# Two products instead of one in each group of a graph network's first layer, and edge counts spread over later passes

## The chip, the cores and the metric

The kernel runs on one core of a Trainium2 chip. A core has TensorE (matrix products, PE in the profile), VectorE (DVE), ScalarE (ACT), GpSimd (POOL) and SyncE (SP), each with its own queue of instructions, and they wait for one another by semaphores. SyncE only issues transfers; GpSimd issues the indirect ones (gathers and scatters by a list of indices). The metric is the device time of one execution in microseconds (us), the median of several runs.

## The reference

Four graph layers run one after the other on the same 3125 nodes of 64 features and 103125 edges (sorted by their target node), each with a residual and a layer norm:

```
x = _layernorm(x + _L0_gnn_ref(x, edge_index, edge_attr_16, ...))   # first layer
x = _layernorm(x + _L1_gnn_ref(x, edge_index, ...))                 # four attention passes, 8 heads
x = _layernorm(x + _L2_gnn_ref(x, ..., src, dst, edge_type_4))      # five gated steps, 4 edge types
x = _layernorm(x + _L3_gnn_ref(x, ..., edge_weight1, src, dst, edge_type_16))
```

The first layer is what the change touches most:

```
e = edge_attr @ We + be
msg = jax.nn.relu(x[src] + e)
aggr = jax.ops.segment_sum(msg, dst, num_segments=x.shape[0])
h = jax.nn.gelu((x + aggr) @ W1 + b1, approximate=False)
return h @ W2 + b2
```

The second layer's attention pass gathers the rows of the source nodes, forms a softmax over the edges of each target node, and sums the weighted rows per target. The third layer sums over edges of each type; the kernel does this by matrices that hold, for a target, a source and a type, how many edges there are. These counts are computed ahead of that layer, beside the first two.

## The kernel before, in words

Edges are cut into 806 tiles of 128. The first layer works on 62 groups (`NG`) of 13 tiles (`K`); an attention pass on 51 groups (`NGR`) of 16 tiles (`KG`). The passes are called a, b, c and d; in the code they are `layer` 0 to 3.

One group `gi` of the first layer goes through the engines like this:

- GpSimd gathers the source rows of a tile with one indirect transfer each (`gpsimd_gather`, L486) into one of seven buffers (`gb0`). Ahead of tiles 0 and 7 of a group it waits (`eam`) until TensorE has read that buffer seven groups before.
- From group 6 on (`FIRST`), the last tile of a group (`PG = 1`) isn't gathered. TensorE turns its source numbers into a row (`tensor_src_rows`, L684), VectorE compares this row with the node numbers and gets a 0/1 matrix of 25 blocks (`vector_node_hot`, L665, two operations of 2688 and 512 elements a partition), TensorE multiplies it with a table of the nodes' features, split into three bf16 parts (`tensor_node_rows`, L696, 25 products, signal `rows_mm`), and VectorE adds the three parts into the group's buffer (`vector_node_rows`, L673).
- TensorE multiplies the edge attributes (L745) and adds the rows by a product with the identity (L751, signals `eam`), ScalarE applies relu (L733), TensorE forms the sums over target nodes by products with VectorE's one-hot of the targets (L494, L505) in four chunks of 4, 4, 4 and 1 tiles, and VectorE adds each chunk into the result (`vector_add_windows`, L471), waiting for each chunk's signal (`mm`). Three banks hold the chunks, so the fourth chunk's product waits for the first chunk's add.

The order on each engine is written out by hand. On VectorE a group is: one-hot, counts, sometimes segment marks, the 0/1 matrix of group gi+3, the reduce of group gi+2, the adds. On TensorE: source numbers of gi+3, L745, L751, the node products of gi+2, the chunks of L505:

```
for gi in range(NG):
    ...
    t.wait_ge(arrived_l0[q].sem, arrivals_l0(gi))
    if by_products(gi):
        t.wait_ge(rows_made.sem, gi - FIRST + 1)
    ...
    if by_products(gi + 2):
        tensor_node_rows(gi + 2)
    ...
    tensor_products(gi, mb[b], oh0, 65, o_l0, added_l0, 3)
```

The counts: an edge's key is made of its target, source and type. For each tile one operation of VectorE compares the 128 keys of the tile with a row of 512 keys (four tiles, loaded to all 128 partitions by SyncE) and sums the hits; GpSimd later scatters the sums into a table in HBM. Before the change the first layer counts every second tile (`vector_multiplicity`, L339, 403 tiles, rows of 1792 KB for two groups), and pass c the others (`vector_odd_counts`, L1021, 403 tiles, rows of 2048 KB). In a pass, VectorE's order per group is: the edge weights (L1276 to L1288, behind a wait for the maximum and the softmax of this group), the preparation of the next group (L1246, L1238, L1256 to L1269), then the counts.

Of the kernel before, what the change touches and what calls it, by code (L numbers as in the profile page):

```python
# [37 lines left out]
PG, FIRST = 1, 6  # L38
# [21 lines left out]
def build(nc, I, out):  # L60
    with ExitStack() as ctx:
# [82 lines left out]
        cmul = arena[:, 10816:10816 + NT // 2]  # L144
        cval = arena[:, 18306:18306 + 403].bitcast(FP16)
        keyT = arena[:, 10010:10010 + NT]
# [5 lines left out]
        krow = [ACC[:, ACW + KR * 128 * j:ACW + KR * 128 * (j + 1)] for j in range(2)]  # L152
        zero = arena[:, 14950:15750].bitcast(FP16)
        types_in, key_out = dsig("types_in"), dsig("key_out")
        krow_in = [dsig("krow0_in"), dsig("krow1_in")]
# [3 lines left out]
        counted_ready, odd_ready = sig("counts_ready"), sig("odd_counts_ready")  # L159
# [55 lines left out]
        def vector_prep():  # L215
            v.memset(ones[:, :], 1.0).then_inc(*V.one())
            v.memset(onec[:, :], 1.0).then_inc(*V.one())
            v.memset(ACC[:, 0:8 * SL], 0.0).then_inc(*V.one())
            v.memset(ACC[:, 8 * SL:8 * SL + 8 * NTP], -BIG).then_inc(*V.one())
# [93 lines left out]
        def sync_keys():  # L313
            s.dma_start(et4, I["et4T"][:, :]).then_inc(*types_in.one())
            s.dma_start(et4S, I["et4S"][:, :]).then_inc(*types_in.one())
            s.wait_ge(*mark["keys"])
            s.dma_start(key_d, sf).then_inc(*key_out.one())
            s.wait_ge(*mark["zeros"])
            s.dma_start(flag_d.rearrange("(p j) o -> p (j o)", p=128), ACC[:, 4096:4160]).then_inc(*flag0.one())

        count0, unit0 = ps[5][:, 0:128], ps[5][:, 128:129]
        S0 = ACW + 2 * KR * 128
        spare0 = [ACC[:, S0 + 2080 + 512 * j:S0 + 2080 + 512 * (j + 1)] for j in range(4)]

        def first_key(p):

            return 2 * K * p // 4 * 4

        def vector_multiplicity(gi):

            p = gi // 2
            if gi % 2 == 0:
                v.wait_ge(krow_in[p % 2].sem, 16 * (p // 2 + 1))
            v.wait_ge(*V.now())
            for c in range(gi * K + gi * K % 2, (gi + 1) * K, 2):
                q = c // 4 * 4 - first_key(p)
                row = krow[p % 2][:, 128 * q:128 * q + 512]
                hits = row if c % 4 else spare0[c // 4 % 4]
                count = v.scalar_tensor_tensor(out=hits, in0=row, scalar=keyT[:, c:c + 1], in1=unit0.to_broadcast([128, 512]),  # L339
                                               op0=ALU.is_equal, op1=ALU.mult, accum_out=cmul[:, c // 2:c // 2 + 1])  # L340
            count.then_inc(*V.one())
            mark["cmul", gi] = V.now()


# [34 lines left out]

        def sync_multiplicity(gi):  # L380
            p = gi // 2
            if gi == 0:
                s.wait_ge(*key_out.now())
                s.wait_ge(*flag0.now())
                s.wait_ge(*mark["cidx"])
            if gi % 2 == 0:
                if p >= 2:
                    s.wait_ge(*mark["cmul", 2 * p - 3])
                row = key_d.rearrange("p j -> (p j)")[128 * first_key(p):128 * (first_key(p) + KR)]
                s.dma_start(krow[p % 2], row.partition_broadcast(128)).then_inc(*krow_in[p % 2].one())  # L390
                if p < NS2:
                    s.dma_start(cnt4[p][:, 0:2 * HALF * 128].rearrange("p (r c) -> p r c", r=8),
                                zero.unsqueeze(1).to_broadcast([128, 8, 1600])).then_inc(*filled.one())
# [34 lines left out]
        def sync_prep():  # L428
# [11 lines left out]
                        ACC[:, 8 * SL:8 * SL + NTP * 8]).then_inc(*zeroed.one())  # L440
# [172 lines left out]
        hotT = [pool[:, 1600 * j:1600 * j + 1600].bitcast(FP16).rearrange("p (b e) -> p b e", e=128) for j in range(PG)]  # L613
        NODES = ((0, 21, ACC[:, 14624:15968]), (21, 4, arena[:, 9600:9856]))
        nodes = [(b0, n, x.bitcast(FP16).rearrange("p (b e) -> p b e", e=128)) for b0, n, x in NODES]
        src16, ident16 = wl[:, 768:1171].bitcast(FP16), wl[:, 1180:1244].bitcast(FP16)
        mid_node = wl[:, 1250:1251]
        rows_out = ps[3][:, 0:192 * PG]
# [13 lines left out]
        def vector_node_table(step):  # L632
# [12 lines left out]
            elif step == 1:  # L645
                v.tensor_copy(x3[:, :, 1, :], xrest).then_inc(*V.one())
                for b0, n, x in nodes:
                    v.tensor_scalar(x, iota[:, b0:b0 + n].unsqueeze(2).to_broadcast([128, n, 128]), 128.0, mid_node,
                                    ALU.mult, ALU.add).then_inc(*V.one())
# [6 lines left out]
        def vector_node_hot(u):  # L656

            for j in range(PG):
# [5 lines left out]
                for b0, n, x in nodes:  # L664
# [22 lines left out]
        def tensor_node_rows(u):  # L687
# [12 lines left out]
        def vector_l0():  # L700
# [8 lines left out]
            v.memset(unit0, 1.0).then_inc(*V.one())  # L709
# [57 lines left out]
        def sync_l0():  # L767
            s.wait_ge(*mark["l0_ready"])
            s.wait_ge(*zeroed.now())
            for gi in range(NG):  # L770
# [4 lines left out]
                sync_multiplicity(gi)  # L775
# [24 lines left out]
        def vector_l0_end():  # L800
# [11 lines left out]
            v.tensor_copy(cval[:, ::2], cmul).then_inc(*counted_ready.one())  # L812
# [74 lines left out]
        def gpsimd_flags():  # L887
# [6 lines left out]
            g.wait_ge(*counted_ready.now())  # L894
# [30 lines left out]
        frs, grs, nrow = (ACC[0:1, SPL * j:SPL * (j + 1)] for j in (2, 3, 4))  # L925
# [57 lines left out]
        KT = 2 * KG  # L983
        odd_row = [ACC[:, 2 * SPL + 128 * KT * j:2 * SPL + 128 * KT * (j + 1)] for j in range(2)]
        o_k = 2 * SPL + 256 * KT
        odd_key, odd_low = ACC[:, o_k:o_k + NT], ACC[:, o_k + 2 * NT:o_k + 3 * NT].bitcast(I32)
        odd_type, odd_mul = ACC[:, o_k + NT:o_k + 2 * NT].bitcast(I32), ACC[:, o_k + 3 * NT:o_k + 3 * NT + NT // 2]
        odd_unit = ps[7][:, 256:257]
        spare1 = [pool[:, 13000 + 512 * j:13000 + 512 * (j + 1)] for j in range(4)]
        odd_type_in, odd_in = dsig("odd_types_in"), [dsig("odd_keys0_in"), dsig("odd_keys1_in")]  # L990

        def sync_odd_keys(j):
            if j == 0:
                s.dma_start(odd_type, I["et4T"][:, :]).then_inc(*odd_type_in.one())
            if j >= 2:
                s.wait_ge(*mark["odd", j - 2])
            n = min(KT, NTP - KT * j)
            row = key_d.rearrange("p j -> (p j)")[128 * KT * j:128 * (KT * j + n)]
            s.dma_start(odd_row[j % 2][:, 0:128 * n], row.partition_broadcast(128)).then_inc(*odd_in[j % 2].one())

        def vector_odd_keys():
# [1355 lines left out]
```

## Time and profile before

| | |
|---|---|
| Median of 3 runs | 10123.56 us (10121.13 to 10127.07) |
| The profiled execution's own time | 10109.63 us |
| Its span, first to last instruction | 10108.2 us |
| Busy: TensorE, VectorE, ScalarE, GpSimd | 59%, 41%, 22%, 55% of the span |
| Mean granted TensorE clock | 0.745 of full speed |
| First layer, from the first one-hot to the last | 76.4 to 1203.7 us |
| Gathers of passes a, b, c | 1358 to 2533, 2772 to 3958, 4205 to 5379 us |

The profile is of one execution. It names instructions by their line (L471), the tiles that they write and read, and the engine. For idle time it gives a releaser, the event that ended it; "issue" is time in which the engine waited for nothing that the profile shows, "remote" is a releaser that the profile does not show as an instruction of this core. All windows below are in us from the start of the span.

### The profile page before, as it was taken

How to read it: one execution, taken by the hardware profiler on the slowest of the kernel's cores; microseconds unless marked ns; L12 is line 12 of the kernel's file. 1: busy time of each engine (PE TensorE's matmuls, PEld its weight loads, DVE VectorE, ACT ScalarE, POOL GpSimd, SP SyncE). 2: the span in 40 equal slices, each digit the busy share in tenths (PEclk: the TensorE clock that was granted, in tenths of full speed). 3: DMA queues.
4: the chain of work that ended last, by engine and by line, in shares of the span. 5: the costliest groups of instructions: out<-in, count | busy, mean ns of one | idle time of the engine just before them, and what ended most of it. 6: DMA issues, size and time to landing. Idle time of an engine off the chain costs nothing.

```text
span 10108.2 us, 114467 instructions
## 1 busy us (share of the span) xinstructions
PE 5999.6 (59%) x41103; PEld 5229.1 (52%) x41103; DVE 4169.0 (41%) x8605; ACT 2219.2 (22%) x5853; POOL 5538.2 (55%) x5774
## 2 busy tenths in 40 slices
PE   3666635554456666455554577777619999933333
PEld 2444424444346665344444467677419999922222
DVE  6666723333334444255554445544302222223223
ACT  0000012222123333022221244444101111111111
POOL 7666366666566665666666666666570000046665
PEclk7777756667577877566666799999559999965555
DMA  5555152222133332133331555555018888821111
GB/s 166 181 176 174 63 45 54 54 54 53 25 97 98 98 99 68 47 103 96 101 99 32 145 154 152 154 153 151 6 43 339 339 339 332 306 69 23 23 24 22
DMA packets 438987, 1202.24 MB, mean 119 GB/s; under 512 B 160833, under 2 KB 234434, under 8 KB 397778
## 3 DMA queue, kind: packets, MB, share of 16 engines
q1 hardware_dynamic: 203188, 707.03, 20.1%
q0 software_dynamic: 235232, 487.88, 19.3%
q8 instruction: 327, 5.36, 0.2%
q14 instruction: 240, 1.97, 0.1%
HBM read 1071.01 MB, written 120.95 MB: 118 GB/s over the span
## 4 chain that ended last, share of the span: by engine, by line
PE 32%; another core or an unknown queue 29%; DVE 15%; issue 11%; ACT 6%; POOL 3%; DVEq 1%; DMA 1%; ACTq 1%; SPq 0%
PE ps L1388 14%; PE ps L2052 10%; ACT ACC L1346 5%; DVE ACC L471 4%; POOL pool L1415 3%; DVE ACC L339 2%; PE ps L1665 2%; DVE pool L494 1%; DVE pool L1288 1%; DVE pool L1238 1%; DVE pool L665 1%; DVEq L454 1%; DVEq L471 1%; PE ps L1653 1%
## 5 line engine op out<-in xcount | busy, mean ns | idle before, releaser
L1388 PE MATMUL ps<-pool 128*106 128x128 f32 (+2 forms) x19344 | 2988.4, 320 | 1004.9 <-issue 463.9
L1388 PEld LDWEIGHTS ps<-pool 128*106 128x106 f32 (+2 forms) x19344 | 2779.8, 196 | 1201.5 <-issue 720.2
L1346 ACT ACTIVATE ACC<-ps 72x256 f32 (+1 forms) x2418 | 1010.2, 418 | 2559.4 <-remote 1772.9
L486 POOL DMA_INDIRECT ACC<-t,ACC x416 | 392.5, 944 | 1537.0 <-DVE ps L1929 1335.5
L872 POOL DMA_INDIRECT cnt_d<-pool x806 | 823.7, 1022 | 487.1 <-issue 239.6
L1415 POOL DMA_INDIRECT pool<-d_h,srcT_s x806 | 768.3, 953 | 466.6 <-PE ps L1388 233.6
L1415 POOL DMA_INDIRECT pool<-a_h,srcT_s x806 | 779.7, 967 | 396.0 <-issue 224.9
L1415 POOL DMA_INDIRECT pool<-b_h,srcT_s x806 | 762.9, 947 | 423.6 <-issue 209.7
L1415 POOL DMA_INDIRECT pool<-c_h,srcT_s x806 | 763.7, 948 | 411.1 <-issue 224.8
L471 DVE TENSOR_TENSOR ACC<-ACC,ps 65x128 f32 (+1 forms) x1612 | 454.1, 282 | 1216.5 <-remote 911.2
L505 PE MATMUL ps<-pool 128*65 128x128 f32 (+1 forms) x2392 | 457.3, 356 | 815.5 <-issue 430.4
L1288 DVE TENSOR_TENSOR pool<-pool,ps 128x1024 f32<-128x1024 f32 (+1 forms) x807 | 928.2, 1213 | 0.0
L505 PEld LDWEIGHTS ps<-pool 128*65 128x65 f32 (+1 forms) x2392 | 380.4, 186 | 884.3 <-issue 476.0
L2052 PE MATMUL ps<-pool,ACC 128*128 128x192 bf16 x8600 | 754.7, 247 | 0.0
L2052 PEld LDWEIGHTS ps<-pool,ACC 128*128 128x128 f16 x8600 | 714.5, 98 | 33.3 <-issue 16.7
L486 POOL DMA_INDIRECT ACC<-i_x,srcT_s x545 | 529.0, 971 | 288.0 <-issue 154.2
L1342 ACT ACTIVATE ACC<-ps 106x512 f32 x806 | 482.6, 599 | 836.0 <-PE ps L1388 597.3
L1256 DVE TENSOR_TENSOR_SCAN pool<-pool,small,ps 128x128 f32<-128x128 f32 (+1 forms) x204 | 97.6, 479 | 1316.2 <-remote 1030.3
L1276 DVE TENSOR_TENSOR ps<-ps,wsT 128x128 f32<-128x128 f32 (+1 forms) x204 | 60.5, 296 | 1157.1 <-remote 727.4
L1377 PE MATMUL ps<-ident,pool 128*128 128x128 f32 (+1 forms) x204 | 83.1, 407 | 746.4 <-ACT pool L1320 665.4
L1238 DVE TENSOR_TENSOR pool<-ps,rel 128x1024 f32<-128x1024 f32 x404 | 486.6, 1215 | 17.5 <-remote 15.9
L486 POOL DMA_INDIRECT pool<-t,ACC x390 | 367.9, 943 | 183.5 <-issue 114.0
(325 smaller groups left out, 7078.0 us busy)
## 6 DMA issues: line engine op xcount, KB each, us to landing
ACC<-cnt_d SPq DMA_DIRECT2D x172, 1600.0 KB
pool<-cnt_d SPq DMA_DIRECT2D x88, 1600.0 KB
cnt_d<-pool SPq DMA_DIRECT2D x26, 3200.0 KB
ACC<-key_d SPq DMA_DIRECT2D x31, 1792.0 KB
ACC<-key_d SPq DMA_DIRECT2D x25, 2048.0 KB
pool<-seg_d SPq DMA_DIRECT2D x100, 129.0 KB
cnt_d<-pool POOLq DMA_INDIRECT x806
pool<-a_h,srcT_s POOLq DMA_INDIRECT x806
```

The costliest lines, as they stand in the source:

```text
L339: count = v.scalar_tensor_tensor(out=hits, in0=row, scalar=keyT[:, c:c + 1], in1=unit0.to_broadcast([128, 512]), op0=ALU.is_equal, op1=ALU ...
L471: add = v.tensor_tensor(out=win, in0=win, in1=ps[bk][0:FA, 128 * i:128 * i + 128], op=ALU.add)
L486: g.indirect_dma_start(out=gb[b][:, k, :], out_offset=None, in_=table, in_offset=bass.IndirectOffsetOnAxis(ap=idx[:, c:c + 1], axis=0)).th ...
L505: mm = t.matmul(ps[u % banks][0:FA, 128 * i:128 * i + 128], msg[:, k0 + i, :], oh[b][:, k0 + i, :], start=True, stop=True)
L872: g.indirect_dma_start(out=cnt_d, out_offset=bass.IndirectOffsetOnAxis(ap=cidx[:, c:c + 1], axis=0), in_=cval[:, c:c + 1], in_offset=None) ...
L1238: v.tensor_tensor(out=ohr[:, k:k + n, :], in0=count.unsqueeze(1).to_broadcast([128, n, 128]), in1=rel[:, c:c + n].unsqueeze(2).to_broadcas ...
L1288: product = v.tensor_tensor(out=gv, in0=gv, in1=wk[:, q:q + n_, :].unsqueeze(3).to_broadcast([128, n_, 8, C]), op=ALU.mult)
L1342: a.activation(win[:, 0:4, bass.ds(reg, 128)], pl[0].rearrange("p (i c) -> p i c", c=128), ACT.Copy)
L1346: a.activation(win[:, 0:NPL, bass.ds(reg, 128)], pl[0].rearrange("p (i c) -> p i c", c=128), ACT.Copy).then_inc(*(tile_out if last else A) ...
L1388: mm = t.matmul(o, gbr[:, tile % RT, M * i:M * i + M], oh, start=True, stop=True)
L1415: g.indirect_dma_start(out=gbr[:, c % RT, 0:RW], out_offset=None, in_=ht, in_offset=bass.IndirectOffsetOnAxis(ap=srcT[:, c:c + 1], axis=0) ...
L2052: mm = t.matmul(ps[b % 2][:, 0:192], ring[u % NR][:, i, :], table[:, sb_, q, :, :].rearrange("p k f -> p (k f)"), start=(j == 0), stop=(j ...
```

## The change

- `PG` goes from 1 to 2: from group 6 on, two tiles of a group are made by products and 11 are gathered. Both 0/1 matrices are made by one operation of 3200 elements a partition; TensorE sends a `rows_mm` signal after each of the two sets of 25 products; the reduce reads both.
- The counts are split in another way, over quads (four tiles): the first layer counts 62 tiles (one per group), pass a 102 (two per group), pass b 478 (8 or 12 per group), pass c 164 (2 or 4 per group). The rows of keys are loaded accordingly, 256 KB at a time in the first layer.
- The operation that counts writes its hits as fp16, and keys and sums lie elsewhere in memory; pass c no longer makes its own keys. The scatters wait for the counts of each stage where they reach them.

```
-PG, FIRST = 1, 6
+PG, FIRST = 2, 6
+Q_A, Q_B = 31, 82
...
+        COUNTED = {"l0": (0, Q_A, (0, 2)), "a": (Q_A, Q_B - Q_A, (0, 2)), "b": (Q_B, NQ - Q_B, (0, 1, 2, 3)), "c": (0, Q_B, (1, 3))}
...
+        def quads_of(name, gi):
+            q0, n, _ = COUNTED[name]
+            return range(q0 + n * gi // NGR, q0 + n * (gi + 1) // NGR)
+
+        def vector_tile_counts(name, q, row, which, unit):
+
+            hits = count_hits[name].bitcast(FP16).rearrange("p (j c) -> p j c", c=512)
+            v.wait_ge(*V.now())
+            for j, k in enumerate(which):
+                c = 4 * q + k
+                if c < NT:
+                    count = v.scalar_tensor_tensor(out=hits[:, j, :], in0=row, scalar=keyT[:, c:c + 1],
+                                                   in1=unit.to_broadcast([128, 512]), op0=ALU.is_equal, op1=ALU.mult,
+                                                   accum_out=cmul[:, c:c + 1])
+            count.then_inc(*V.one())
...
+        def vector_counts_l0(gi):
+            q = gi // 2
             if gi % 2 == 0:
-                v.wait_ge(krow_in[p % 2].sem, 16 * (p // 2 + 1))
...
+                v.wait_ge(rows_in[q % 2].sem, 16 * (q // 2 + 1))
+            vector_tile_counts("l0", q, count_rows["l0"][q % 2], (gi % 2 * 2,), onec[:, 0:1])
+            mark["counts", "l0", gi] = V.now()
...
-                for b0, n, x in nodes:
-                    made = v.tensor_tensor(out=hotT[j][:, b0:b0 + n, :],
-                                           in0=src_row[:, j, :].unsqueeze(1).to_broadcast([128, n, 128]),
-                                           in1=x, op=ALU.is_equal)
-                made.then_inc(*hot_made.one())
+                v.tensor_tensor(out=hotT[j], in0=src_row[:, j, :].unsqueeze(1).to_broadcast([128, NB, 128]), in1=nodes,
+                                op=ALU.is_equal).then_inc(*hot_made.one())
...
-            v.tensor_reduce(out=gb0[u % GB0][:, K - PG:K, :], in_=rows_out.rearrange("p (t k f) -> p t f k", t=PG, k=3),
+            v.tensor_reduce(out=gb0[u % GB0][:, K - PG:K, :], in_=ps[3][:, 0:384].rearrange("p (t k f) -> p t f k", t=2, k=3),
...
-                    mm = t.matmul(rows_out[:, 192 * j:192 * j + 192], hotT[j][:, b, :],
+                    mm = t.matmul(rows_out[j], hotT[j][:, b, :],
...
-                vector_multiplicity(gi)
+                vector_counts_l0(gi)
...
-                    g.wait_ge(*odd_ready.now())
+                if i in (0, 2 * Q_A, 2 * Q_B, NT // 2):
+                    g.wait_ge(counts_ready.sem, (0, 2 * Q_A, 2 * Q_B, NT // 2).index(i) + 1)
...
-                    if layer == 2:
-                        vector_odd_counts(gi)
+                    if layer < 3:
+                        vector_counts(name, gi, r0)
```

`vector_counts` does for the passes what `vector_counts_l0` does for the first layer: it waits for the row of a pair of groups, and counts the quads of one group with `vector_tile_counts`.

## Rows read from the trace of the kernel before

**Rows 1.** Stretches: first layer, passes a, b, c; busy us of each engine.

```profile
276.00:1126.00 850.00, 538.82 (x2820) 393.11 (x2820) 568.85 (x1435) 45.48 (x94) 532.02 (x562) 0.78 0.52 169
1358.00:2533.00 1175.00, 582.92 (x3267) 519.38 (x3268) 403.44 (x804) 300.13 (x810) 779.03 (x806) 0.69 0.23 54
2772.00:3958.00 1186.00, 752.93 (x4769) 701.18 (x4770) 477.69 (x781) 383.66 (x809) 762.41 (x807) 0.77 0.36 98
4205.00:5379.00 1174.00, 613.64 (x3254) 539.79 (x3255) 630.08 (x1460) 299.02 (x809) 763.24 (x806) 0.68 0.34 100
```

**Rows 2.** One-hots of the first layer (L494) from 276 to 1126 us.

```profile
L494 DVE TENSOR_TENSOR pool<-ps,rel x48: 1879/1880/1892, 276.2 to 1125.9; 128x1664 f32<-128x1664 f32 x48
```

**Rows 3.** Timeline of GpSimd: start, us, instruction [idle before, its releaser].

```profile
327.78 0.94 POOL L486 DMA_INDIRECT ACC<-i_x,srcT_s  x1 [3.74 <-PE ps L751]
...
1054.06 0.94 POOL L486 DMA_INDIRECT ACC<-i_x,srcT_s  x1 [4.89 <-PE ps L751]
...
1071.62 0.94 POOL L486 DMA_INDIRECT ACC<-i_x,srcT_s  x1 [2.88 <-remote]
...
1106.66 0.94 POOL L486 DMA_INDIRECT pool<-i_x,srcT_s  x1 [2.85 <-PE ps L751]
...
1120.38 0.94 POOL L486 DMA_INDIRECT pool<-i_x,srcT_s  x1 [0.30 <-issue]
```

**Rows 4.** Timeline of VectorE.

```profile
344.34 1.53 DVE L471 TENSOR_TENSOR ACC<-ACC,ps 65x128 f32 x4 [6.30 <-remote]
...
1069.82 1.53 DVE L471 TENSOR_TENSOR ACC<-ACC,ps 65x128 f32 x4 [6.89 <-remote]
...
1108.31 1.88 DVE L494 TENSOR_TENSOR pool<-ps,rel 128x1664 f32<-128x1664 f32 x1
...
1110.11 0.73 DVE L339 SCALAR_TENSOR_TENSOR ACC<-ACC,pool,ps 128x512 f32<-128x512 f32 x1
...
1114.79 1.55 DVE L665 TENSOR_TENSOR pool<-ps,ACC 128x2688 f16<-128x2688 f16 x1
...
1116.26 0.41 DVE L665 TENSOR_TENSOR pool<-ps,pool 128x512 f16<-128x512 f16 x1
...
1116.86 1.53 DVE L471 TENSOR_TENSOR ACC<-ACC,ps 65x128 f32 x4
...
1118.58 1.53 DVE L471 TENSOR_TENSOR ACC<-ACC,ps 65x128 f32 x4 [0.20 <-DVE ACC L471]
...
1123.95 1.53 DVE L471 TENSOR_TENSOR ACC<-ACC,ps 65x128 f32 x4 [3.84 <-remote]
...
1125.88 1.88 DVE L494 TENSOR_TENSOR pool<-ps,rel 128x1664 f32<-128x1664 f32 x1
...
1139.22 1.88 DVE L494 TENSOR_TENSOR pool<-ps,rel 128x1664 f32<-128x1664 f32 x1
```

**Rows 5.** Timeline of TensorE beside the same group.

```profile
1110.25 2.83 PE L505 MATMUL ps<-pool 128*65 128x128 f32 x24 [2.14 <-DVE pool L494]
...
1118.44 0.69 PE L505 MATMUL ps<-pool 128*65 128x128 f32 x2 [5.35 <-DVE ACC L471]
...
1121.90 1.78 PE L751 MATMUL ps<-pool,ident 128*128 128x448 f32 x4
...
1123.52 2.23 PE L696 MATMUL ps<-pool 128*128 128x192 bf16 x25
```

**Rows 6.** VectorE's waits, 276 to 1126 us: total us, times, longest.

```profile
DVE ACC L471 <- remote: 197.3, 53, 7.0
```

**Rows 7.** Groups by line, 276 to 1126 us: busy us, mean ns, idle before.

```profile
L339 DVE SCALAR_TENSOR_TENSOR ACC<-ACC,pool,ps 128x512 f32<-128x512 f32 x306 | 207.7, 739 | 0.0
```

**Rows 8.** VectorE by line, 2900 to 3900 (b), 4300 to 5300 us (c).

```profile
L1276 DVE TENSOR_TENSOR ps<-ps,wsT 128x128 f32<-128x128 f32 x42 | 12.6, 300 | 307.9 <-remote 176.1 <-PE ps L1377 129.1 <-issue 2.7
...
L1021 DVE SCALAR_TENSOR_TENSOR ACC<-ACC,ps 128x512 f32<-128x512 f32 x172 | 127.8, 743 | 0.0
L1276 DVE TENSOR_TENSOR ps<-ps,wsT 128x128 f32<-128x128 f32 x43 | 12.8, 298 | 193.0 <-issue 90.0 <-remote 80.0 <-PE ps L1377 23.0
```

More of the change, by code:

```diff
@@ L318, in sync_keys @@
             s.wait_ge(*mark["zeros"])
[L319 to L331, printed above, removed]
-            if gi % 2 == 0:
-                v.wait_ge(krow_in[p % 2].sem, 16 * (p // 2 + 1))
[L334 to L342, printed above, removed]
+            s.dma_start(flag_d.rearrange("(p j) o -> p (j o)", p=128), ACC[:, ACW + 8 * NTP:ACW + 8 * NTP + 64]).then_inc(*flag0.one())
@@ new lines, in sync_count_rows_l0 @@
+        def sync_count_rows_l0(gi):
+            q = gi // 2
+            if gi == 0:
+                s.wait_ge(*key_out.now())
+                s.wait_ge(*flag0.now())
+                s.wait_ge(*mark["cidx"])
+            if gi % 2 == 0:
+                if q >= 2:
+                    s.wait_ge(*mark["counts", "l0", 2 * q - 3])
+                row = key_rows[512 * q:512 * q + 512]
+                s.dma_start(count_rows["l0"][q % 2], row.partition_broadcast(128)).then_inc(*rows_in[q % 2].one())
+                if q < NS2:
+                    s.dma_start(cnt4[q][:, 0:2 * HALF * 128].rearrange("p (r c) -> p r c", r=8),
+                                zero.unsqueeze(1).to_broadcast([128, 8, 1600])).then_inc(*filled.one())
@@ L989, in build @@
[L989 to L999, printed above, removed]
@@ L1012, in vector_odd_counts @@
-        def vector_odd_counts(gi):
-            j, (c0, n) = gi // 2, GR[gi]
-            if gi % 2 == 0:
-                v.wait_ge(odd_in[j % 2].sem, 16 * (j // 2 + 1))
-            v.wait_ge(*V.now())
-            for c in range(c0 + 1, c0 + n, 2):
-                q = c // 4 * 4 - KT * j
-                row = odd_row[j % 2][:, 128 * q:128 * q + 512]
-                hits = row if c % 4 == 3 else spare1[c // 4 % 4]
-                count = v.scalar_tensor_tensor(out=hits, in0=row, scalar=odd_key[:, c:c + 1], in1=odd_unit.to_broadcast([128, 512]),
-                                               op0=ALU.is_equal, op1=ALU.mult, accum_out=odd_mul[:, c // 2:c // 2 + 1])
-            count.then_inc(*V.one())
-            mark["odd", j] = V.now()
+        count_unit = ps[7][:, 256:257]
@@ new lines, in pair_quads, with sync_count_rows, vector_counts @@
+        def pair_quads(name, p):
+            return range(quads_of(name, 2 * p)[0], quads_of(name, min(2 * p + 1, NGR - 1))[-1] + 1)
+        def sync_count_rows(name, p):
+            if p >= 2:
+                s.wait_ge(*mark["counts", name, 2 * p - 3])
+            q = pair_quads(name, p)
+            s.dma_start(count_rows[name][p % 2][:, 0:512 * len(q)],
+                        key_rows[512 * q[0]:512 * (q[-1] + 1)].partition_broadcast(128)).then_inc(*rows_in[p % 2].one())
+        def vector_counts(name, gi, r0):
+            p = gi // 2
+            if gi % 2 == 0:
+                v.wait_ge(rows_in[p % 2].sem, r0[p % 2] + 16 * (p // 2 + 1))
+            for q in quads_of(name, gi):
+                k = 512 * (q - pair_quads(name, p)[0])
+                vector_tile_counts(name, q, count_rows[name][p % 2][:, k:k + 512], COUNTED[name][2], count_unit)
+            mark["counts", name, gi] = V.now()
@@ L1025, in vector_odd_counts @@
             if gi == NGR - 1:
-                v.wait_ge(*V.now())
-                v.tensor_copy(cval[:, 1::2], odd_mul).then_inc(*odd_ready.one())
+                vector_counts_done(name)
         def vector_quad_slots(gi):
@@ L1303, in vector_pass @@
                 vector_edge_prepare(0)
[L1304 to L1305 removed]
+                if layer < 3:
+                    v.memset(count_unit, 1.0).then_inc(*V.one())
+                    r0 = [x.sent for x in rows_in]
                 for gi in range(NGR):
```

87 lines of the change are left out of this document (33 added, 54 removed).

## The prediction

> **What bounds the kernel now.** I read the table of stretches first, then the first layer's own timelines, engine by engine. In the first layer's steady stretch no engine is full: of 850 us GpSimd is busy 532, VectorE 569, TensorE 539 [rows 1]. So the reader should look for what passes the turn from one engine to the next. One group of 13 tiles takes (1125.9 - 276.2)/47 = 18.08 us [rows 2].
>
> GpSimd gathers in bursts of 12. From the first to the last start of one burst are 11 steps in 1120.38 - 1106.66 = 13.72 us, so 1.247 us a gather and 14.97 us a burst; then it waits 2.85 us for TensorE's read of a buffer (L751) [rows 3]. That gives 14.97 + 2.85 - 0.30 (the usual step is in the wait) = 17.5 us, a little under the mean period. Most bursts start like that, or like the one at 1071.62 after 2.88 us. Some start later: idle over 3.3 us ahead of them, 15 times in this stretch, the first at 327.78, the last at 1054.06 [rows 3]. With 32 periods of 17.5 us the other 15 take (849.7 - 560)/15 = 19.3 us.
>
> Now the same group on the other engines. TensorE finishes the first three chunks of products (L505, 24 of them) at 1110.25 + 2.83 = 1113.08 [rows 5]. VectorE adds the first chunk at 1116.86 and the second at 1118.58, both without a wait, but the third only at 1123.95, after 3.84 us put down to "remote" [rows 4]. Its product had been done for 10.9 us. GpSimd's last gather ended at 1120.38 + 0.94 = 1121.32, and the add starts 2.6 us later. The waits sum says that this is the rule: 53 such waits in the stretch, 197.3 us [rows 6]. I read it so: while GpSimd issues gathers, a signal that TensorE sends comes through late, the first few of a burst do come through, and the rest come when the burst has drained. In a late burst it is already the second chunk that is held: 6.89 us until 1069.82, after the burst that began at 1054.06 [rows 3, 4]. I count this in 13 of the 15 late bursts (first at 344.34, last at 1069.82) and in 4 of the other 32. After GpSimd's last gather, the period is 1139.22 - 1125.88 = 13.3 us [rows 4], and no add waits for a signal.
>
> **The change, part by part.**
> *Gathers.* 56 groups (6 to 61) lose one gather each: 56 x 1.247 = 69.8 us of GpSimd. If GpSimd sets the pace, a group falls to 17.5 - 1.25 = 16.3 us.
>
> *VectorE in the first layer.* It loses 306/47 = 6.5 counts a group [rows 7] at (1114.79 - 1110.11)/7 = 0.67 us each [rows 4], and keeps one: -3.7 us. It gains a second compare of the 0/1 matrix. Both compares now have 3200 elements a partition; from 1.55 us for 2688 and 0.41 for 512 [rows 4] I estimate 1.82 us each, so +1.7 us, and +0.2 us for a reduce of twice the size. VectorE's own work goes from 13.3 to about 11.5 us and stays under any period named here.
>
> *TensorE.* 25 more products take 2.23 us [rows 5] where it waits for VectorE anyway (products end 1113.08, the next start 1118.44). They send one more signal, and it stands ahead of that of the group's first chunk. This is the term on which I decide. VectorE's second compare of the next group and the reduce wait for it, the adds are queued behind them, the next group's sums over its rows (L751) wait for the last chunk, and GpSimd for those. The first chunk now takes the place in the order of signals that the second has had.
>
> A held first chunk would cost: from the first gather to the add 1123.95 - 1106.66 = 17.3, less one gather 16.0 us; its four adds until the last chunk's product 1118.44 - 1116.86 = 1.6; from there to the end of L751 (1121.90 + 1.78) - 1118.44 = 5.2 [rows 3 to 5]. Sum 22.9 us. Not held: 16.3 us. The two make today's 18.08 us when a share of (18.08 - 16.3)/6.6 = 0.27 of the groups is held. Today the second chunk is held in 17 of 47 = 0.36. But a held group ends long after its burst, so the next burst is a late one, and in late bursts 13 of 15 = 0.87 are held. From a burst on time, 4 of 32 = 0.13 are held; of the rest about half come late, because a first chunk that comes between 8.3 us (VectorE's earliest: 1.7 us to the one-hot and 6.6 us of work) and 11.9 us (1118.58 - 1106.66, where the second is added now) ends L751 at 15.1 to 18.7 us, around 16.3. With these odds a late burst follows a late one nearly always, and the held share comes to 0.8. I take 0.65, between 0.36 and 0.8 and nearer the upper end, as no row shows how the order works out with two matrices: 0.65 x 22.9 + 0.35 x 16.3 = 20.6 us, +2.5 us a group. It applies to the groups that have products and a burst beside them, some 50: **+125 us**. The bounds are -62 us (below) and 4.8 x 50 = +240 us.
>
> The Trainium skill speaks to this price: by "TensorE: Matmul & The Clock Gate", section "The cost: per-tile semaphore tail", each further signal of a run of products adds some 26 ns. By that page the added signals cost 56 x 0.026 = 1.5 us, and the time would be the first rival's. The rows here show a signal 10.9 us late beside gathers, so I go by them.
>
> *Counts.* Pass a gets 2 a group, 2 x 0.67 = 1.3 us; pass b 8 in 33 groups and 12 in 18, 5.4 or 8.0 us; pass c falls from 2 x 172/43 = 8 (its row stands for two that differ in the tile written) to 3.2 a group. They stand at the end of VectorE's group, ahead of its wait for the softmax (L1276). That wait is 307.9/42 = 7.3 us a group in pass b, and was 193.0/43 = 4.5 in pass c with 5.4 us of counts [rows 8]. So the cover in b holds for 8 counts, and falls short by 0.7 us on the mean with 12. Pass c, with its counts, needed 1174 us for its gathers, pass a without any 1175 [rows 1]: what lies in the wait costs nearly nothing. Bounds for b: 0, and 18 groups x 4 us = 72 us if the waits that are shorter than the mean decide; I take +12 us, near the cheap end as pass c is the nearest row. For c I take back 4 us and for a nothing (the least it could be; if its cover were gone it would be 51 x 1.3 = 66 us).
>
> *Key rows, memory moves, waits.* The rows of keys shrink from 31 x 1792 KB to 31 x 256 KB in the first layer and are spread over the passes; SyncE's queue there gets waits on VectorE's counts like those pass c had, behind which only the next rows and lists stand. The scatters that use counts of a and b come after those passes. I cost these at 0; without cover a late row would stall VectorE once in two groups.
>
> **Sum.** 10109.6 (the profiled execution; its span is 10108.2) + 125 + 12 - 4 = 10243 us. The runs' median is 13.9 us over the profiled one, so in its terms about **10257 us**.
>
> **Rivals.**
> 1. *Gathers alone count: faster.* The second signal comes through with the first, as the first two chunks' do in the group shown. Then -69.8 us, and with 8 us for passes and longer chains -62: 10048, or 10062 in terms of the median. For it: bursts on time hold only 4 of 32 second chunks, and VectorE reaches its adds earlier than now. Against it: the 15 late bursts. It decides when under a quarter of the groups is held.
> 2. *Given back: no change.* The held share settles at 0.2 to 0.3, and the gather's 1.25 us goes into longer waits: 10110 to 10130.
> 3. *Pass b's VectorE becomes the bound.* Priced above: up to +72 us on either case. With rival 1 it ends at 10134, no gain.
> 4. *Locked.* Every burst late, every first chunk held: +240 us, 10370.
> That the change does not do what it says, fewer gathers, I see no way for.
>
> **How the numbers follow.** The forecast (some held, rival 4 included) has 0.55, rival 1 0.33, rival 2 0.10, the rest 0.02; rival 3 shifts some of rival 1 to rival 2. A difference under 0.2% (20 us) could not be told from none here. So faster 0.35, same 0.10, slower 0.55. The likeliest case's own range is 10150 to 10385. As both signs hold much of the chance, the range runs from rival 1, somewhat better, to the locked case: 10045 to 10385.
>
> **What would show it.** If I am right: GpSimd's bursts of 11 with waits of 5 to 9 us between them, VectorE's wait of several us named "remote" ahead of the first chunk of a group (today none in the group shown), a period of 20 us or more between one-hots. If rival 1: bursts 16.3 us apart, and the long wait still ahead of the second or third chunk. For rival 3: the wait before L1276 in pass b gone, and its gathers longer than 1186 us. I am wrong if the first chunk still passes, since then every other term is small.

## The result: 1.3% slower, and the profile after

The changed kernel takes 10250.6 us (median of 6 runs, 10236.1 to 10278.8), the kernel before 10123.9 us (6 runs, 10109.6 to 10133.3): a ratio of 1.0129, 95% interval 1.0114 to 1.0145. The profiled execution after took 10273.1 us (span 10271.9), near the top of its runs, while that of before (10109.6) was the lowest of its own. So the two traces differ by 163.7 us and the medians by 126.7.

The table of stretches after, first layer and passes a, b, c, beside [rows 1]; each pass's stretch runs from its first gather to its last. The columns are the length, then busy us and count of TensorE, its weight loads, VectorE, ScalarE and GpSimd, then the granted TensorE clock, the DMA share and GB/s:

```profile
276.00:1126.00 850.00, 518.41 (x3443) 388.81 (x3443) 419.13 (x780) 40.89 (x80) 431.16 (x443) 0.76 0.34 113
1508.00:2684.00 1176.00, 592.25 (x3271) 518.48 (x3271) 472.22 (x999) 300.35 (x810) 778.14 (x807) 0.69 0.26 66
2930.00:4119.00 1189.00, 745.92 (x4762) 702.54 (x4763) 782.49 (x1679) 384.06 (x810) 763.74 (x806) 0.78 0.43 124
4376.00:5550.00 1174.00, 596.14 (x3271) 515.38 (x3272) 478.69 (x997) 299.21 (x810) 764.64 (x807) 0.70 0.27 72
```

The passes are as long as before (1175, 1186 and 1174 us then), with more of VectorE's work in a and b and less in c. Pass a starts at 1508 instead of 1358 us, so 150 of the 163.7 us are in the first layer. There every engine is less busy than before in the same 850 us, GpSimd 431 instead of 532, VectorE 419 instead of 569: the groups wait more. Their period, from VectorE's one-hots:

```profile
L511 DVE TENSOR_TENSOR pool<-ps,rel x48: 1879/1880/1891, 266.5 to 1266.8; 128x1664 f32<-128x1664 f32 x48
```

That is (1266.8 - 266.5)/47 = 21.28 us, 18.08 before [rows 2]. Where it goes shows in one group, on three engines. First GpSimd, whose first gathers of three bursts follow each other here:

```profile
1112.47 0.94 POOL L503 DMA_INDIRECT pool<-i_x,srcT_s  x1 [3.17 <-PE ps L763]
...
1124.95 0.94 POOL L503 DMA_INDIRECT pool<-i_x,srcT_s  x1 [0.30 <-issue]
1136.90 0.94 POOL L503 DMA_INDIRECT pool<-i_x,srcT_s  x1 [11.01 <-PE ps L763]
...
1154.35 0.94 POOL L503 DMA_INDIRECT ACC<-i_x,srcT_s  x1 [3.60 <-PE ps L763]
```

A burst now has 11 gathers, still (1124.95 - 1112.47)/10 = 1.25 us apart, but from the burst at 1112.47 to the next are 24.4 us, and then 17.5. Most groups lie between these two: of the 40 steps of the one-hots from 266.5 to 1113.5 us, one is 15.3 us, and the others are 18.1 to 24.0. TensorE beside the first of these bursts:

```profile
1112.68 4.29 PE L709 MATMUL ps<-pool 128*128 128x192 bf16 x50
1116.80 1.89 PE L522 MATMUL ps<-pool 128*65 128x128 f32 x13
1118.88 0.27 PE L522 MATMUL ps<-pool 128*65 128x128 f32 x1 [0.19 <-issue]
1119.59 0.53 PE L522 MATMUL ps<-pool 128*65 128x128 f32 x3 [0.44 <-issue]
...
1123.14 0.80 PE L522 MATMUL ps<-pool 128*65 128x128 f32 x3 [1.58 <-issue]
1131.98 0.69 PE L522 MATMUL ps<-pool 128*65 128x128 f32 x2 [8.04 <-DVE ACC L488]
```

And VectorE (L680 is the compare of the 0/1 matrices, L686 the reduce, L488 the adds):

```profile
1113.51 1.88 DVE L511 TENSOR_TENSOR pool<-ps,rel 128x1664 f32<-128x1664 f32 x1
...
1115.97 1.82 DVE L680 TENSOR_TENSOR pool<-ps,ACC 128x3200 f16<-128x3200 f16 x1
1128.19 1.82 DVE L680 TENSOR_TENSOR pool<-ps,ACC 128x3200 f16<-128x3200 f16 x1 [10.40 <-remote]
1129.94 0.55 DVE L686 TENSOR_REDUCE ACC<-ps 128x128 f32<-128x384 f32 x1
1130.40 1.52 DVE L488 TENSOR_TENSOR ACC<-ACC,ps 65x128 f32 x4
...
1136.15 1.88 DVE L511 TENSOR_TENSOR pool<-ps,rel 128x1664 f32<-128x1664 f32 x1
```

The second set's products end at 1112.68 + 4.29 = 1116.97 by the profile (ends of products are modelled there). VectorE's second compare, which waits for them, starts at 1128.19: 11.2 us later, and 2.3 us after the burst's last gather ended (1124.95 + 0.94 = 1125.89). Two things differ from the forecast: the long wait stands ahead of the second compare, not of the first add, and TensorE itself no longer runs through: after 50 + 13 products it goes in small steps with "issue" gaps. The last two products, which had to wait for VectorE, come after the drain, and so does everything behind them. The small steps are not in every group, though. Beside the next burst, from 1136.90, TensorE runs its 50 products and then these without a gap between them:

```profile
1141.23 2.78 PE L522 MATMUL ps<-pool 128*65 128x128 f32 x24
```

There VectorE's second compare starts at 1144.27, after a wait of 2.64 us put down to "remote", and 2.9 us after the end of the 50 products (1137.11 + 4.29 = 1141.40).

The waits of VectorE from 276 to 1126 us (total, times, longest), beside [rows 6]:

```profile
DVE pool L680 <- remote: 196.4, 34, 10.3
DVE ACC L488 <- remote: 84.9, 36, 5.6
```

Ahead of the compares 196 us, ahead of the adds 85, in the 40 groups of that stretch. Before, all of the 197 us stood ahead of the adds, in 47 groups.

Last, VectorE's wait for the softmax in passes b (3060 to 4060 us) and c (4460 to 5460), beside [rows 8]:

```profile
L1267 DVE TENSOR_TENSOR ps<-ps,wsT 128x128 f32<-128x128 f32 x42 | 12.5, 299 | 65.2 <-PE ps L1369 38.0 <-remote 27.2
...
L1267 DVE TENSOR_TENSOR ps<-ps,wsT 128x128 f32<-128x128 f32 x43 | 12.9, 299 | 267.1 <-remote 173.1 <-issue 69.1 <-PE ps L1369 24.9
```

In b it fell from 7.3 to 65.2/42 = 1.6 us a group, in c it grew from 4.5 to 267.1/43 = 6.2.

### The profile page after: what moved, and what is told of

Same layout as the page of the kernel before. It is cut to its first block, busy times and chain, and to the rows that moved or that the text cites. A ratio compares the mean times of both kernels' runs of the same rounds, so it can differ in the third digit from the quotient of the medians.

```text
span 10271.9 us, 117481 instructions
## 1 busy us (share of the span) xinstructions
PE 6032.9 (59%) x42559; PEld 5257.8 (51%) x42559; DVE 4289.0 (42%) x8605; ACT 2222.0 (22%) x5853; POOL 5504.1 (54%) x5718
## 4 chain that ended last, share of the span: by engine, by line
PE 31%; another core or an unknown queue 31%; DVE 13%; issue 12%; ACT 7%; POOL 2%; DVEq 1%; ACTq 1%; DMA 1%; SPq 0%; POOLq 0%
PE ps L1380 12%; PE ps L2044 10%; ACT ACC L1338 5%; DVE ACC L488 4%; DVE pool L680 1%; PE ps L1657 1%; POOL pool L1407 1%; DVE pool L1279 1%; PE ps L709 1%; DVE ACC L343 1%; PE ps L757 1%; DVE pool L1229 1%; DVEq L471 1%; PE ps L1634 1%
## 5 line engine op out<-in xcount | busy, mean ns | idle before, releaser
L522 PE MATMUL ps<-pool 128*65 128x128 f32 (+1 forms) x2392 | 414.3, 318 | 909.9 <-issue 515.0
L488 DVE TENSOR_TENSOR ACC<-ACC,ps 65x128 f32 (+1 forms) x1612 | 454.1, 282 | 1135.2 <-remote 806.8
L522 PEld LDWEIGHTS ps<-pool 128*65 128x65 f32 (+1 forms) x2392 | 321.0, 162 | 992.5 <-issue 570.4
L503 POOL DMA_INDIRECT ACC<-i_x,srcT_s x505 | 503.1, 996 | 417.8 <-PE ps L763 271.2
L1369 PE MATMUL ps<-ident,pool 128*128 128x128 f32 (+1 forms) x204 | 79.2, 388 | 685.2 <-ACT pool L1312 552.7
L343 DVE SCALAR_TENSOR_TENSOR ACC<-ACC,ps 128x512 f16<-128x512 f32 x642 | 444.2, 743 | 5.0 <-DVE ACC L343 1.4
```

Of the source, the lines that this page charges most:

```text
L343: count = v.scalar_tensor_tensor(out=hits[:, j, :], in0=row, scalar=keyT[:, c:c + 1], in1=unit.to_broadcast([128, 512]), op0=ALU.is_equal, ...
L488: add = v.tensor_tensor(out=win, in0=win, in1=ps[bk][0:FA, 128 * i:128 * i + 128], op=ALU.add)
L503: g.indirect_dma_start(out=gb[b][:, k, :], out_offset=None, in_=table, in_offset=bass.IndirectOffsetOnAxis(ap=idx[:, c:c + 1], axis=0)).th ...
L522: mm = t.matmul(ps[u % banks][0:FA, 128 * i:128 * i + 128], msg[:, k0 + i, :], oh[b][:, k0 + i, :], start=True, stop=True)
```

## The experiments

The kernels ran on four chips, each beside runs of the kernel before on the same chip; ratios are to those. "Period" is the mean step of the one-hots between 266 and 1110 us, first to last, in the profiled execution (21.19 for the change); "pass a" is the start of its first gather there. All compute every output.

| kernel | ratio, 95% interval | period, us | pass a, us |
|---|---|---|---|
| e1, change with one signal for both sets | 1.0117, 1.0097 to 1.0137 | 19.55 | 1419.2 |
| e2, moved counts alone | 1.0038, 1.0024 to 1.0053 | 18.78 | 1373.8 |
| e3, before with a signal more | 1.0001, 0.9991 to 1.0010 | 17.74 | 1353.2 |
| e4, two tiles alone | 1.0251, 1.0234 to 1.0269 | 22.50 | 1588.9 |
| e5, before with 25 products more | 1.0288, 1.0271 to 1.0306 | 23.82 | 1663.2 |
| e6, change with a pause in the burst | 1.0103, 1.0081 to 1.0124 | 21.05 | 1480.4 |
| e7, e1 with more slack | 0.9971, 0.9962 to 0.9981 | 17.86 | 1322.4 |
| e8, before with that slack | 1.0173, 1.0156 to 1.0190 | 21.93 | 1549.8 |
| e9, e7 with a drain between bursts | 0.9964, 0.9951 to 0.9976 | 17.81 | 1302.3 |
| e10, e2 with that drain | 1.0032, 1.0020 to 1.0044 | 18.56 | 1362.8 |
| e11, before with 12 products more | 1.0095, 1.0080 to 1.0111 | 19.71 | 1448.9 |
| e12, e7 with chunks first | 1.0353, 1.0338 to 1.0367 | 25.02 | |

### Is it the signal? (e1, e3)

e1: both sets of products send one signal, after the second.

```diff
-                mm.then_inc(*rows_mm.one())
+            mm.then_inc(*rows_mm.one())
...
-                    v.wait_ge(rows_mm.sem, PG * (u - 1 - FIRST) + j + 1)
+                    v.wait_ge(rows_mm.sem, u - FIRST)
...
```

> The changed kernel, but TensorE signals once per group, after the second set of products; both compares of the next group and the reduce wait for that one signal. The work is the same. Theory (a signal sent beside gathers comes late, and the change put one more ahead of the first chunk's): the order is that of the kernel before again, with bursts of 11: one-hots 16.3 to 18.6 us apart and a total of 10020 to 10130 us. Rival (the 25 more products and the second compare make the chain longer by themselves): nothing comes back, period 20.5 us or more, total within 30 us of the changed kernel's 10250.

e3: the kernel before, with a signal after the 13th of its 25 products that nobody waits for.

```diff
...
+                    if b == NB // 2:
+                        mm.then_inc(*half_mm.one())
```

> The kernel before with one addition: TensorE also signals after the 13th of a group's 25 products, to a semaphore that nobody waits for. No work is added. Theory (signals count, not work): the first chunk's signal moves back one place, period 19 to 22.9 us, total 10180 to 10350 us. Rival (work and chain length count): within 10 us of the kernel before, 10115 to 10135.

e3 costs nothing: 10037.2 us beside 10035.1. And with the second signal taken away, e1 stays at 1.0117, an interval that overlaps the change's. (Its profiled execution, 10118.0 us, was the lowest of its runs, so its period flatters it.) The count of signals is not the cause. That was my theory, and it falls.

### Which half of the change? (e2, e4)

e2: the change with one tile by products, so the counts are moved and nothing else.

```diff
-PG, FIRST = 2, 6
+PG, FIRST = 1, 6
...
```

> The changed kernel with one tile by products instead of two: the counts spread over the passes, without the second set. Theory: the first layer keeps its period of 17.5 to 18.1 us and the total lies at 10105 to 10150 us, the passes giving 0 to 25 us. Rival (the counts that were moved, their rows of keys or the new places in memory cost the time): 10190 us or more, of which the passes show at least 60.

e4: the kernel before with two tiles by products, its counts where they were.

```diff
-PG, FIRST = 1, 6
+PG, FIRST = 2, 6
```

> The kernel before with two tiles by products and its old counts (6.5 a group in the first layer, 8 in pass c). Theory: the second set's signal costs here what it costs in the change, period 21 to 24 us as VectorE also has 3.7 us more to do, total 10240 to 10380 us. Rival (the counts that were moved cost the time): the gathers saved show, 10045 to 10110 us.

The second tile is what costs, 2.5% alone, as expected of e4; beside it the moved counts give half back (1.0251 to 1.0129), though alone they cost 0.4%, where e2 was expected to keep the period. That small loss isn't in the passes: from pass a's first gather to the end e2 needs 10071.5 - 1373.8 = 8697.7 us of its span, e3 10048.0 - 1353.2 = 8694.8. It is in the first layer, where some bursts of e2 run into one; whether that is what costs is tried in e10. On GpSimd's timeline of e2, from one burst on time to the next that is:

```profile
363.97 0.94 POOL L503 DMA_INDIRECT pool<-i_x,srcT_s  x1 [2.63 <-remote]
...
381.27 1.50 POOL L503 DMA_INDIRECT ACC<-i_x,srcT_s  x1 [2.64 <-remote]
...
395.88 0.94 POOL L503 DMA_INDIRECT ACC<-i_x,srcT_s  x1 [0.30 <-issue]
...
410.86 0.95 POOL L503 DMA_INDIRECT ACC<-i_x,srcT_s  x1 [0.30 <-issue]
422.66 0.94 POOL L503 DMA_INDIRECT ACC<-i_x,srcT_s  x1 [10.86 <-PE ps L763]
```

A burst on time takes 17.3 us; the one from 381.27 runs through 24 gathers without a pause, and then GpSimd waits 10.9 us: 41.4 us for two groups instead of 34.6.

### Is it the work of the products? (e5, e11)

e5: the kernel before, with a second set of the same 25 products ahead of the one that is used, into columns of PSUM that nothing reads. No signal, compare or wait is added, and no gather taken away.

```diff
...
-                for b in range(NB):
-                    mm = t.matmul(rows_out[:, 192 * j:192 * j + 192], hotT[j][:, b, :],
-                                  ..., start=(b == 0), stop=(b == NB - 1))
+                for out_ in (twin, rows_out):
+                    for b in range(NB):
+                        mm = t.matmul(out_, hotT[j][:, b, :],
+                                      ..., start=(b == 0), stop=(b == NB - 1))
```

> The kernel before with a second set of 25 products per group, of the same 0/1 matrix, into columns that nobody reads, ahead of the set that is used; no signal, compare or gather is changed. Theory now (what counts is how late in a burst TensorE sends its signals; 2.15 us more of products push them past some 4 us, where they are held): period 19 to 21 us, total 70 to 180 us over the kernel before. Rival (only the number of signals counts): within 10 us of the kernel before. Rival (TensorE has the time, it waits anyway): the same.

e11: the same with 12 products in the extra set.

```diff
-                for out_ in (twin, rows_out):
-                    for b in range(NB):
+                for out_, n in ((twin, 12), (rows_out, NB)):
+                    for b in range(n):
...
```

> As the run with 25 more products and no more signals, but 12 more (some 1.05 us): the signal of the node products leaves at some 3.4 us of a late burst instead of 2.4 (kernel before) or 4.5 (25 more). Theory (what counts is how late in the burst it leaves): between them, period 19 to 22 us, 0.5 to 2% over the kernel before. Rival (a threshold between 3.4 and 4.5 us): within 0.3% of the kernel before.

This is the cause. No product more (e3): +0.01%; 12 more: +0.95%; 25 more: +2.88%, more than the whole change, and 292 us where 70 to 180 were expected. The first-layer period goes 17.74, 19.71, 23.82 us, so it grows by 6.1 us for 25 products that take 2.2 [rows 5]: the time of the products themselves is not the price. TensorE in a group of e5, then VectorE (its one compare, L665, waits for the products), then GpSimd's burst and the next:

```profile
638.66 4.29 PE L697 MATMUL ps<-pool 128*128 128x192 bf16 x50
642.79 1.96 PE L505 MATMUL ps<-pool 128*65 128x128 f32 x14
645.62 1.01 PE L505 MATMUL ps<-pool 128*65 128x128 f32 x5 [0.87 <-issue]
...
657.93 0.69 PE L505 MATMUL ps<-pool 128*65 128x128 f32 x2 [8.23 <-DVE ACC L471]
```

```profile
654.28 1.56 DVE L665 TENSOR_TENSOR pool<-ps,ACC 128x2688 f16<-128x2688 f16 x1 [9.48 <-remote]
```

```profile
638.46 0.95 POOL L486 DMA_INDIRECT ACC<-i_x,srcT_s  x1 [9.18 <-PE ps L752]
...
652.21 0.94 POOL L486 DMA_INDIRECT ACC<-i_x,srcT_s  x1 [0.30 <-issue]
662.68 0.94 POOL L486 DMA_INDIRECT ACC<-i_x,srcT_s  x1 [9.53 <-PE ps L752]
```

It is the picture of the changed kernel: the products end at 642.95, the compare starts at 654.28, 1.1 us after the end of the last gather (653.15), and TensorE is in steps after 50 + 14 products. VectorE was free for that compare at 654.28 - 9.48 = 644.80, behind the modelled end of the products, so by these times it had nothing to wait for.

The three amounts also differ in the signal that is held. VectorE's waits from 276 to 1126 us, e11 first, then e5 (L471 the adds, L665 the compare):

```profile
DVE ACC L471 <- remote: 221.4, 66, 6.2
DVE pool L665 <- remote: 17.9, 14, 2.5
```

```profile
DVE pool L665 <- remote: 287.4, 33, 11.5
DVE ACC L471 <- remote: 35.8, 17, 5.0
```

Without added products the waits stand ahead of the adds alone [rows 6], with 12 nearly all still do, and with 25 most stand ahead of the compare, one signal earlier in TensorE's order. No signal was added or moved in these runs.

Once e5's gathers are over (the last starts at 1417.06) the same extra products cost next to nothing. One-hots of e5 behind it:

```profile
1427.98 1.88 DVE L494 TENSOR_TENSOR pool<-ps,rel 128x1664 f32<-128x1664 f32 x1
...
1441.92 1.88 DVE L494 TENSOR_TENSOR pool<-ps,rel 128x1664 f32<-128x1664 f32 x1
```

13.9 us, where the kernel before has 13.3 [rows 4]; VectorE hardly idles in either. So the price is one of work beside gathers. Whether TensorE's signals are late by themselves or its work ahead of them is slower than the modelled ends say, these rows don't tell.

### Can the wait be taken off the path? (e6 to e10)

e6: in the changed kernel, GpSimd waits before its 7th gather until its first six have landed.

```diff
+                    if tiles(gi) == K - PG and k == 6:
+                        g.wait_ge(*arrived[b].now())
```

> The changed kernel, but from group 6 on GpSimd waits ahead of a group's 7th gather until the six before it have landed: a pause of some 2.6 us in the middle of a burst. It adds 2.3 us of waiting to GpSimd per group. Theory (held signals come through when gathers stop): second compares start at 8 to 11 us of the burst instead of at 15.7, period 19 to 20.5 us (21.2 without the pause), total 0.3 to 1.0% over the kernel before instead of 1.3%. Rival (signals are late for another reason, or the chain is simply too long): period 21.2 us or longer by up to 2.3, 1.3 to 2.4% over the kernel before.

The pause (GpSimd idle for 1.7 to 6.5 us ahead of the 7th gather, 3.8 on the mean of 40) pays for itself and no more: 1.0103 beside the change's 1.0129, intervals that overlap, and a period of 21.05 us, not the 19 to 20.5 expected. That it lets signals through earlier isn't shown.

e7: e1, with four PSUM banks instead of three for the chunk products, and each group's one-hot made a group earlier.

```diff
-                vector_onehot(gi, oh0, o_l0, count0)
+                if gi + 1 < NG:
+                    vector_onehot(gi + 1, oh0, o_l0, count0)
...
-                tensor_products(gi, mb[b], oh0, 65, o_l0, added_l0, 3)
+                tensor_products(gi, mb[b], oh0, 65, o_l0, added_l0, (0, 1, 2, 5))
```

> The one-signal variant with more slack between the engines: four PSUM banks for the chunks instead of three, so that the fourth chunk doesn't wait for the add of the first, and the one-hot of a group made a group earlier. Theory (a held signal costs only where the loop waits for it within the same burst): period 16.3 to 18 us, total 30 to 90 us under the kernel before. Rival (the work on TensorE or VectorE bounds the period): 19.5 us as with one signal alone, 1.2% over the kernel before.

e8: the same slack in the kernel before, with one tile by products and the old counts (the same lines).

> The kernel before with the same slack (four banks, one-hot a group earlier). Theory: the period falls from 17.7 to 18.1 us to the burst's 17.5 us, 0 to 35 us less. Rival (without GpSimd's waits at its buffers two bursts run into one and signals are held twice as long, as in the run with the counts alone): period 18.5 us or more, 20 to 80 us over the kernel before.

e9: e7, and GpSimd waits at a group's start until the gathers of the group before have landed.

```diff
+                    if k == 0 and gi and tiles(NG - 1) < K:
+                        g.wait_ge(*arrived[(gi - 1) % nb].now())
```

> The variant with slack and one signal, and GpSimd waits at the start of each first-layer group until the gathers of the group before have landed, so that no two bursts run into one. That adds some 2.3 us of waiting to GpSimd where bursts ran together. Theory (what is left of the loss there are double bursts, in which signals are held for up to 37 us): no wait of VectorE over 17 us, period 16.3 to 17 us after 17.1, total 30 to 80 us under the kernel before. Rival (GpSimd is near its bound, the wait only costs): 17.5 us or more, no faster than the kernel before.

e10: the same lines in e2.

> The counts alone (one tile by products), with the same wait of GpSimd at each group's start. Theory (with fewer counts VectorE and TensorE run ahead, GpSimd's bursts run together, and that cost the 0.4%): bursts of 12 only, period 17.5 to 17.9 us after 18.8, total from 30 us under to 5 us over the kernel before. Rival (the passes or the counts' new place cost it): still 0.2 to 0.6% over the kernel before.

With slack the change gains: e7 is 0.3% faster than the kernel before (26 us, where 30 to 90 were expected), e9 0.4%. Which of e7's parts does it, the bank or the one-hot, isn't shown; and e9's period, 17.81 us, misses the 16.3 to 17 expected. The two intervals overlap, and they ran on different chips, so the drain's own worth isn't shown; what it does shows in VectorE's longest waits, in e7 first, then in e9 (both 276 to 1126 us):

```profile
DVE pool L680 <- remote: 201.9, 16, 37.0
```

```profile
DVE pool L682 <- remote: 148.5, 16, 13.3
```

Without it, bursts run into one another and a signal waits up to 37 us; with it, GpSimd waits out its landings, as at 617.26 here, and no wait is longer than 13.3:

```profile
617.26 1.85 POOL L505 DMA_INDIRECT ACC<-i_x,srcT_s  x1 [2.73 <-DMA ACC<-i_x,srcT_s]
```

The same slack makes the kernel before 1.7% slower (e8), where a gain was the theory: its bursts, of 12, run together and VectorE waits up to 52.8 us at a time. In e10 the drain parts the bursts again but doesn't mend the moved counts (1.0032 beside e2's 1.0038, period 18.56 us), so that joined bursts cost e2 anything isn't shown, and the cause of that loss stays open.

### Does the order help? (e12)

e12: e7 with TensorE's chunk products ahead of the products of the 0/1 matrices, and VectorE's adds ahead of the compares.

```diff
-                if by_products(gi + 2):
-                    tensor_node_rows(gi + 2)
...
                 tensor_products(gi, mb[b], oh0, 65, o_l0, added_l0, (0, 1, 2, 5))
+                if by_products(gi + 2):
+                    tensor_node_rows(gi + 2)
```

> The variant with slack and one signal (0.3% under the kernel before), and in another order: TensorE forms a group's chunks ahead of the two sets of node products, and VectorE adds the chunks ahead of the compares. The work is the same; the chunks' signals leave some 4 us earlier in the burst, and the node products' signal has until the next burst. Theory (when a signal leaves, and whether the loop waits for it in the same burst, is all that counts): period 16.3 to 17 us, total 0.5 to 1.0% under the kernel before. Rival (what remains there is work, or bursts that run together): no better than 0.3% under.

A miss by 4%: 1.0353. TensorE beside the burst that starts at 576.75, then VectorE, then the DMA view from 580 to 595 us (its queues with packets, MB and share):

```profile
577.75 3.02 PE L522 MATMUL ps<-pool 128*65 128x128 f32 x26 [0.63 <-issue]
580.61 2.80 PE L709 MATMUL ps<-pool 128*128 128x192 bf16 x32
583.85 0.33 PE L709 MATMUL ps<-pool 128*128 128x192 bf16 x2 [0.44 <-issue]
585.31 0.24 PE L709 MATMUL ps<-pool 128*128 128x192 bf16 x1 [1.14 <-issue]
...
592.36 1.46 PE L709 MATMUL ps<-pool 128*128 128x192 bf16 x8 [0.38 <-issue]
```

```profile
578.94 1.53 DVE L488 TENSOR_TENSOR ACC<-ACC,ps 65x128 f32 x4 [4.23 <-PE ps L522]
580.68 1.53 DVE L488 TENSOR_TENSOR ACC<-ACC,ps 65x128 f32 x4 [0.20 <-issue]
...
593.93 3.56 DVE L680 TENSOR_TENSOR pool<-ps,ACC 128x3200 f16<-128x3200 f16 x2 [9.51 <-PE ps L709]
```

```profile
q0 software_dynamic: 296, 0.30, 11.0%
```

The chunks' signals come through at once now, as was wanted. But the 50 products, 4.3 us in the changed kernel, take from 580.61 to 593.82, 13.2 us. Again TensorE runs through its first products beside a burst, here 26 + 32 = 58 (63 in the changed kernel's group above, 64 in e5's; in the group of before only 25 + 24 = 49, and no gaps [rows 5]), and goes in steps until the burst has drained. The gaps are put down to "issue", so to no wait that the profile shows; they sum to 6.3 of the 8.9 us more. The granted clock falls too, from 1.00 (the 2.4 GHz level, 577 to 581 us) to a mean of 0.72 in these 15 us and to 0.50 (1.2 GHz, 593 to 597 us) once TensorE has gone in steps, so a part of the rest can be the clock's. What holds TensorE isn't shown. Other transfers are not needed for it: in these 15 us the gathers' queue is the only one that moves packets. Around the burst at 701.25, where such gaps sum to 4.7 us, only the gathers' queue and SyncE's move packets (697 to 721 us).

The Trainium skill, "Runtime: NRT & Kernel Launch", section "Instruction fetch mechanics", has each sequencer fetch its next page of instructions over a DMA queue of its own, mostly hidden. The trace of e12 has packets of the kind "instruction" on two queues, 23 and 14 from 276 to 1126 us, but none in the two stretches above, so the steps there are no wait for such a packet.

## Why the prediction was right in sum, and where a step was wrong

**Gathers.** Right in size, 1.25 us each, and right that GpSimd doesn't set the pace: the bursts are shorter and the waits between them longer, 11.0 and 3.6 us in the groups shown. Over the stretch they come to (214.7 + 79.2 + 2.3)/40 = 7.4 us a group, within the 5 to 9 forecast.

**VectorE.** Right: a compare of 1.82 us, a reduce of 0.55, and no engine bound there. Behind the last gather the changed kernel's period is 11.8 us (one-hots at 1302.62, 1314.42, 1326.20), forecast 11.5.

**TensorE's products at nothing: the step that failed.** I put 25 more products "where it waits for VectorE anyway", and that is wrong beside gathers: alone they cost 2.9% (e5), and 12 of them 0.95% (e11). **"They send one more signal, and it stands ahead of that of the group's first chunk"**, the term on which I decided, had the wrong cause: the signal by itself costs nothing (e3), and taking it away gives little back (e1). What counts is how much TensorE has to do in a burst before the signal that is awaited, or how late in the burst that signal leaves, which these runs don't part. TensorE idle in a table of stretches was no room for more work in this place.

The Trainium skill, "TensorE: Matmul & The Clock Gate", section "The cost: per-tile semaphore tail", gives some 26 ns for each further increment of a semaphore by the products of a run of tiles. For e3's 56 groups that is an estimate of 1.5 us, and the 2.1 us measured there (-9 to +10 by its interval) agree, but can't confirm so small a price. It was the forecast that took a late signal for a dear one.

**The held group.** Forecast 22.9 us from burst to burst, 24.4 in the group shown. I had the first add released by the drain; in fact the second compare and the reduce are, and the adds stand 1130.40 - 1128.19 = 2.2 us behind them. By the sign that I had set for being wrong, a first chunk that still passes, the mechanism missed: its add waits for no signal of its own here. A group that isn't held long was put at 16.3 us, and took 17.5. The share of 0.65 then gave 20.6 us where 21.3 was measured, nearer to the 21.6 that the odds of late bursts had given. But the steps of 18.1 to 24.0 us with one of 15.3 are not a mixture of two kinds of group, 65 of 22.9 us to 35 of 16.3, so that the mean came out is in part luck.

**Counts.** Pass b's cover is nearly used up, as feared, but it still covers: b's gathers last 3 us longer, not 12, and c's are no shorter. From pass a's first gather to the end the traces differ by 163.7 - 150 = 14 us, which two single executions don't settle; e2 beside e3 has 3 us there. What I left out is that fewer counts change the first layer as well: for the worse alone (e2), for the better beside two tiles (e4 against the change).

**Sum and rivals.** +125 us in the first layer was forecast, the traces show +150 and the medians +127 in all. The total came out near 10257 partly by luck, through a wrong cause whose size was read from the right rows: late signals beside bursts. Rival 1 (only the gathers count) falls with the period; rival 2 (given back) too. Rival 3 (pass b) came close and cost nearly nothing. Rival 4, every group locked, is nearer to what e5 shows with 23.8 us a group than to the change.

## What to carry to other kernels

An engine that idles beside another's burst of gathers may have no room there: before moving work into that place, run the work alone, as dummy copies that nobody reads, and read the period. Take a signal and the work ahead of it apart in two runs, since the trace shows only that the waiter was late. A loop whose awaited signals come through only between bursts wants slack of a burst in its buffers (e7); look then whether bursts join (e8), and bound them by a wait (e9).

## What the runs showed of the hardware that was not expected

- In the groups shown TensorE ran 58 to 64 products at pace beside a burst of GpSimd's gathers and then went in steps, with gaps of 0.2 to 1.9 us, until the burst was over (the changed kernel, e5, e12). VectorE or TensorE came free 1.1 to 2.3 us after the last gather's end, and 50 products took 13.2 us instead of 4.3 (e12). It is not so in every group: beside the changed kernel's burst at 1136.90 74 products ran without a gap.
- The price of added products there grows faster than their number: 12 cost 0.95%, 25 cost 2.88%; without gathers beside them 25 cost 0.6 us in the group shown, in which VectorE hardly idles.
- With 1 count a group on VectorE in the first layer instead of 6.5 [rows 7], and the rest moved to the passes, a kernel was 0.4% slower (e2), and with more slack one was 1.7% slower (e8). In both, bursts of gathers join; that this is the cause isn't shown, and for e2 the drain of e10 speaks against it.
